# A selective-scan layer with its feed-forward: softplus in one ScalarE operation from PSUM, three slots for the scanned states, new places

**Trace summary.** How to read it: one execution, slowest core, us unless ns; L and a number is a source line. 1 busy time by engine, 2 the same in 40 slices (tenths; PEclk the granted TensorE clock), 3 DMA queues, 4 the chain that set the end, 5 groups by cost and what they waited for, 6 DMA issues and landing times.

```text
span 987.5 us, 14609 instructions
## 1 busy us (share of the span) xinstructions
PE 870.2 (88%) x4410; PEld 637.7 (65%) x4410; DVE 888.9 (90%) x1167; ACT 834.4 (84%) x1689; POOL 884.7 (90%) x431
## 2 busy tenths in 40 slices
PE   8297668999899989999899989999899989687996
PEld 3154445668756866668656767668666776566885
DVE  3498999999999899999999999999999899999930
ACT  3876777799789998899988998899988998799765
POOL 2499899998999999999999999999999999999920
PEclk9698788999999989999999999999999999899999
DMA  7345544554445636645456544555455443333201
GB/s 229 109 153 187 155 141 156 173 170 153 143 153 186 192 107 188 183 148 173 133 171 198 161 146 144 195 173 158 121 174 178 154 161 107 76 81 79 74 3 42
DMA packets 87582, 143.98 MB, mean 146 GB/s; under 512 B 11088, under 2 KB 24912, under 8 KB 87504
## 3 DMA queue, kind: packets, MB, share of 16 engines
q1 hardware_dynamic: 87232, 142.53, 46.2%
q10 hardware_dynamic: 272, 0.52, 0.1%
HBM read 138.30 MB, written 4.72 MB: 145 GB/s over the span
## 4 chain that ended last, share of the span: by engine, by line
POOL 35%; issue 23%; DVE 18%; ACT 12%; PE 11%; DMA 1%; DVEq 0%; POOLq 0%; ACTq 0%
POOL dbu L457 21%; POOL gg L470 9%; DVE dA L774 4%; DVE h L774 4%; PE pa L855 3%; PE pc L855 2%; POOL du L484 2%; ACT dA L569 2%; DVE gd L807 2%; PE y L866 2%; DVE dA L767 2%; PE pb L855 1%; POOL dbu L451 1%; DVE h L767 1%; ACT dev L506 1%
## 5 line engine op out<-in xcount | busy, mean ns | idle before, releaser
L457 POOL TENSOR_TENSOR dbu<-du,bbc 128x1024 f32<-128x1024 f32 x224 | 524.9, 2372 | 0.1
L569 ACT ACTIVATE dA<-delta,A 128x512 f32<-128x512 f32 x448 | 298.6, 686 | 72.5 <-DVE gd L807 35.8
L470 POOL TENSOR_TENSOR gg<-h,cbc 128x1024 f32<-128x1024 f32 x96 | 227.8, 2373 | 22.8 <-DVE h L774 21.6
L866 PE MATMUL y<-ident,gd 128*128 128x128 f32 x1280 | 187.0, 278 | 30.5 <-DVE gd L807 29.8
L807 DVE TENSOR_TENSOR gd<-dA,cbc 128x512 f32<-128x512 f32 x280 | 183.6, 679 | 11.6 <-PE y L866 11.6
L866 PEld LDWEIGHTS y<-ident,gd 128*128 128x128 f32 x1280 | 153.4, 144 | 62.0 <-DVE gd L807 33.9
L774 DVE TENSOR_TENSOR_SCAN dA<-dA,dbu 128x512 f32<-128x512 f32 x160 | 188.6, 1214 | 1.4 <-ACT dA L569 0.7
L774 DVE TENSOR_TENSOR_SCAN dA<-dA,state,dbu 128x512 f32<-128x512 f32 x120 | 148.4, 1274 | 0.1
L774 DVE TENSOR_TENSOR_SCAN h<-dA,dbu 128x512 f32<-128x512 f32 x96 | 113.0, 1209 | 7.7 <-ACT dA L569 7.3
L855 PE MATMUL pb<-x1T,w 128*128 128x256 f32 x416 | 103.7, 393 | 9.9 <-ACT hid L721 8.2
L855 PE MATMUL pb<-w,hid 128*128 128x256 f32 x480 | 109.9, 380 | 1.7 <-issue 1.2
(11 more groups left out here) (159 smaller groups left out, 1376.8 us busy)
## 6 DMA issues: line engine op xcount, KB each, us to landing
bbc<-bc_rows SPq DMA_DIRECT2D x224, 256.0 KB, 3.7
cbc<-bc_rows SPq DMA_DIRECT2D x224, 256.0 KB, 3.6
xT<-in_xT SPq DMA_DIRECT2D x8, 512.0 KB, 5.3
xz<-in_xT SPq DMA_DIRECT2D x8, 512.0 KB, 5.0
out<-y SPq DMA_DIRECT2D x16, 256.0 KB, 2.3
bbc<-bc_rows SPq DMA_DIRECT2D x32, 128.0 KB, 3.2
cbc<-bc_rows SPq DMA_DIRECT2D x32, 128.0 KB, 3.1
w<-in_w SPq DMA_DIRECT2D x2, 1024.0 KB, 8.7
```

The lines of the kernel that those rows point to most:

```text
L457: nc.gpsimd.tensor_tensor(dbu[:, t % DB_RING, :].rearrange("p (a l) -> p a l", a=2), du[:, slot_of(s, 2 * half)], bbc[:, t % B_RING, :].un ...
L470: nc.gpsimd.tensor_tensor(gg[:, j % GG_RING, :].rearrange("p (a l) -> p a l", a=parts), h[:, j % H_RING, :].rearrange("p (a l) -> p a l", ...
L569: nc.scalar.activation(dA[:, i % DA_RING, :], delta[:, slot_of(s, k), b, :], ACT.Exp, scale=A[:, k, n:n + 1]).then_inc(s_da, 1)
L866: step = nc.tensor.matmul(y[:, at[0], at[1]:at[1] + P], src[:, a * width + tb * P:a * width + (tb + 1) * P], ident[:], start=fresh, stop=T ...
```

**Timings so far.**

| | before |
|---|---|
| median of 3 runs | 989.91 us (989.45 to 990.65) |
| the profiled execution, its own time | 989.38 us |
| the profiled execution, its span | 987.5 us |
| VectorE busy, 300 to 400 and 500 to 600 us | 95.39 and 95.67 us of 100 |
| GpSimd busy, the same stretches | 96.47 and 97.15 us of 100 |
| TensorE busy, the same stretches | 95.05 and 94.28 us of 100 |
| ScalarE busy, the same stretches | 92.19 and 93.60 us of 100 |
| busy in the whole span: VectorE, GpSimd, TensorE, ScalarE | 888.9, 884.7, 870.2, 834.4 us |
| GpSimd's first `du` starts at | 35.31 us, after 22.90 us idle for `delta` |
| GpSimd's last `gg` ends at | 941.88 us |

**Reference program.**

```python
xz = x @ in_proj_w.T;  xs, z = split(xz)
u = silu(causal_conv(xs, taps=4) + conv_b)
dt_low, Bp, Cp = split(u @ x_proj_w.T)              # 16, 16, 16
dt = dt_low @ dt_proj_w.T + dt_proj_b
delta = softplus(dt + dt_proj_b)
A = -exp(A_log)
dA  = exp(delta * A[n])                             # for each state n
dBu = delta * u * Bp[n]
state = dA * state + dBu                            # along the sequence
y = sum_n state * Cp[n] + u * D
x1 = layernorm(x + (y * silu(z)) @ out_proj_w.T)
out = layernorm(x1 + relu(x1 @ w1.T + b1) @ w2 + b2)
```

**Change tried.** Softplus becomes one activation from the PSUM bank of the dt projection into `delta`. The logarithm's constants, the tile `sp_t`, six semaphores and the three VectorE operations go. The ring of states that GpSimd multiplies has three slots. All the tables of places have new numbers; the ones that the text speaks of are shown.

```diff
-DA_RING, DB_RING, H_RING, GD_RING, GG_RING, B_RING, C_RING = 3, 4, 2, 6, 2, 4, 4
+DA_RING, DB_RING, H_RING, GD_RING, GG_RING, B_RING, C_RING = 3, 4, 3, 6, 2, 4, 4
...
-XD_PE, XD_ACT = (17, 18), 29
-DT_PE, DT_ACT = (27, 27, 33, 37), (36, 36, 36, 37, 37, 41, 41, 42, 42, 46, 47, 48)
-DT_DVE, LN_ACT, DELTA_DVE = (35, 36, 41, 42, 42, 49, 49, 49), (52, 52), (50, 50, 51, 52)
-DU_GP = (54, 54, 54, 58)
+XD_PE, XD_ACT = (17, 18), 27
+DT_PE, DT_ACT = (29, 38, 45, 53), (45, 52, 52, 57)
+DU_GP = (50, 58, 60, 61)
...
-FIRST_DT_PE, FIRST_DT_ACT = (31, 48, 50, 60), (29, 35, 38, 39, 40, 43, 46, 46, 57, 50, 58, 63)
-FIRST_DT_DVE, FIRST_LN_ACT, FIRST_DELTA_DVE = (4, 9, 9, 15, 25, 41, 53, 58), (44, 66), (19, 21, 65, 65)
-FIRST_DU_GP = (32, 36, 70, 72)
+FIRST_DT_PE, FIRST_DT_ACT = (27, 41, 42, 53), (31, 37, 48, 52)
+FIRST_DU_GP = (7, 49, 51, 72)
...
-Z_PE, Z_ACT = (20, 21, 51, 53), (32, 32, 55, 61)
+Z_PE, Z_ACT = (21, 23, 49, 57), (32, 32, 63, 63)
...
-END_OUT_SP = (68, 90, 114, 125)
+END_OUT_SP = (87, 89, 94, 96)
...
-                    for v, at in due(s, q, DT_ACT, first=FIRST_DT_ACT):
-                        c, part = divmod(at, 3)
-                        m = KT * v + c
-                        at = slot_of(v, c)
-                        t = sp_t[:, c, :]
-                        if part == 0:
-                            act.wait_ge(s_dt, m + 1)
-                            if v:
-                                act.wait_ge(s_delta, KT * v)
-                            nc.scalar.activation(t, dt_bank(c), ACT.Abs).then_inc(s_t, 1)
-                            nc.scalar.activation(delta[:, at, c % 2, :], dt_bank(c), ACT.Relu).then_inc(s_t, 1)
-                        elif part == 1:
-                            act.wait_ge(s_t, 2 * m + 2)
-                            nc.scalar.activation(t, t, ACT.Exp, scale=-1.0).then_inc(s_te, 1)
-                        else:
-                            act.wait_ge(s_te, m + 1)
-                            nc.scalar.activation(dt_bank(c), t, ACT.Identity, bias=one[:, 0:1]).then_inc(s_w, 1)
-                    for v, pair in due(s, q, LN_ACT, first=FIRST_LN_ACT):
-                        act.wait_ge(s_te, KT * v + 2 * pair + 2 if v == 0 else KT * (v + 1))
-                        for c in (2 * pair, 2 * pair + 1):
...
-                            nc.scalar.activation(dt_bank(c), sp_t[:, c, :], ACT.Ln, bias=one[:, 0:1]).then_inc(s_ln, 1)
+                    for v, c in due(s, q, DT_ACT, first=FIRST_DT_ACT):
+                        act.wait_ge(s_dt, KT * v + c + 1)
+                        nc.scalar.activation(delta[:, slot_of(v, c), c % 2, :], dt_bank(c),
+                                             ACT.Softplus).then_inc(s_delta, 1)
...
-                    for v, at in due(s, q, DT_DVE, first=FIRST_DT_DVE):
...
-                            nc.vector.scalar_tensor_tensor(out=dt_bank(c), in0=dt_bank(c), scalar=1.0,
-                                                           in1=sp_t[:, c, :], op0=ALU.subtract,
-                                                           op1=ALU.subtract).then_inc(s_fix, 1)
...
-                            nc.vector.tensor_tensor(delta[:, at, c % 2, :], delta[:, at, c % 2, :], dt_bank(c),
-                                                    ALU.subtract).then_inc(s_spv, 1)
-                    for v, c in due(s, q, DELTA_DVE, first=FIRST_DELTA_DVE):
...
-                        nc.vector.scalar_tensor_tensor(out=delta[:, at, c % 2, :], in0=dt_bank(c), scalar=ln1[:, 0:1],
-                                                       in1=delta[:, at, c % 2, :], op0=ALU.subtract,
-                                                       op1=ALU.add).then_inc(s_delta, 1)
...
-                        if c >= 2 and v == 0:
-                            pe.wait_ge(s_delta, c - 1)
-                        elif c >= 2:
-                            pe.wait_ge(s_spv, KT * v + c - 1)
+                        if c >= 2:
+                            pe.wait_ge(s_delta, KT * v + c - 1)
```

More of the change, by code:

```diff
@@ L29 @@
 HALO = TAPS - 1
-DA_RING, DB_RING, H_RING, GD_RING, GG_RING, B_RING, C_RING = 3, 4, 2, 6, 2, 4, 4
+DA_RING, DB_RING, H_RING, GD_RING, GG_RING, B_RING, C_RING = 3, 4, 3, 6, 2, 4, 4
 POOL_STATES = (0, 3, 5, 8, 10, 13), (0, 3, 5, 8, 10, 13)
-X_PE, X_ACT = (0, 1, 4, 4), (4, 6, 12, 13)
-CONV_PE, U_ACT = (1, 1, 1, 2, 5, 8, 9, 11), (9, 9, 19, 19)
-XD_PE, XD_ACT = (17, 18), 29
-DT_PE, DT_ACT = (27, 27, 33, 37), (36, 36, 36, 37, 37, 41, 41, 42, 42, 46, 47, 48)
-DT_DVE, LN_ACT, DELTA_DVE = (35, 36, 41, 42, 42, 49, 49, 49), (52, 52), (50, 50, 51, 52)
@@ L43 @@
-DU_GP = (54, 54, 54, 58)
-FIRST_X_PE, FIRST_X_ACT = (11, 12, 12, 12), (3, 3, 3, 10)
+X_PE, X_ACT = (0, 0, 5, 5), (4, 6, 12, 13)
+CONV_PE, U_ACT = (0, 0, 0, 2, 6, 8, 8, 8), (10, 10, 19, 19)
+XD_PE, XD_ACT = (17, 18), 27
+DT_PE, DT_ACT = (29, 38, 45, 53), (45, 52, 52, 57)
+DU_GP = (50, 58, 60, 61)
+FIRST_X_PE, FIRST_X_ACT = (5, 7, 11, 12), (2, 4, 4, 10)
 FIRST_TAP_DVE = (0, 1, 2)
-FIRST_CONV_PE, FIRST_U_ACT = (15, 17), (6, 10, 13, 27)
-FIRST_DT_PE, FIRST_DT_ACT = (31, 48, 50, 60), (29, 35, 38, 39, 40, 43, 46, 46, 57, 50, 58, 63)
@@ L48 @@
-FIRST_DT_DVE, FIRST_LN_ACT, FIRST_DELTA_DVE = (4, 9, 9, 15, 25, 41, 53, 58), (44, 66), (19, 21, 65, 65)
-FIRST_DU_GP = (32, 36, 70, 72)
+FIRST_CONV_PE, FIRST_U_ACT = (13, 15), (4, 14, 21, 23)
+FIRST_DT_PE, FIRST_DT_ACT = (27, 41, 42, 53), (31, 37, 48, 52)
+FIRST_DU_GP = (7, 49, 51, 72)
 XT_SP, ROWS_SP, XZ_SP = 20, 36, 40
-Z_PE, Z_ACT = (20, 21, 51, 53), (32, 32, 55, 61)
-LAST_Z_PE, LAST_Z_ACT = (2, 3, 20, 20), (24, 24, 36, 36)
-UD_ACT, OPEN_PE, EV_ACT = (-19, -19), 3, (38, 39)
-YT_PE, GATE_DVE = (35, 36), (43, 44)
+Z_PE, Z_ACT = (21, 23, 49, 57), (32, 32, 63, 63)
@@ L57 @@
+LAST_Z_PE, LAST_Z_ACT = (1, 4, 25, 27), (26, 26, 38, 38)
+UD_ACT, OPEN_PE, EV_ACT = (-9, -19), 3, (40, 40)
+YT_PE, GATE_DVE = (35, 37), (43, 44)
 ACC_VE, ACC_POOL = 1, 4
[L59 to L81, removed]
-END_OUT_SP = (68, 90, 114, 125)
+O_PE, POW1_GP, N1_ACT = ((10, 10), (15, 16)), (24, 40), ((25, 26, 26), (39, 39, 42))
@@ new lines @@
+T_PE, T_ACT = (18, 39), ((27, 28, 28), (46, 46, 46))
+F1_PE, F1_ACT = ((23, 27, 29, 30), (42, 45, 46, 51)), ((32, 34, 36, 38), (48, 51, 53, 56))
+F2_PE = ((33, 33, 34, 34), (56, 57, 57, 59))
+POW2_GP, N2_ACT, OUT_SP = (77, 108), ((77, 93, 100), (110, 120, 126)), (104, 126)
+E1_ACT, E2_ACT = (20, 26), (44, 68)
+V1_ACT = ((22, 22, 24), (29, 36, 37))
+V2_ACT = ((49, 60, 76), (87, 93, 95))
+END_O_PE = ((8, 8), (10, 11), (44, 45), (82, 82))
+END_E1_ACT = (16, 20, 52, 88)
+END_V1_ACT = ((16, 16, 17), (20, 22, 31), (56, 58, 59), (92, 93, 93))
@@ new lines @@
+END_V2_ACT = ((48, 49, 51), (74, 78, 82), (110, 111, 115), (120, 120, 122))
+END_POW1_GP = (19, 33, 61, 89)
+END_N1_ACT = ((19, 20, 20), (34, 35, 43), (60, 61, 61), (94, 96, 99))
+END_T_PE = (22, 36, 57, 105)
+END_T_ACT = ((24, 24, 24), (45, 46, 46), (63, 66, 80), (102, 105, 110))
+END_F1_PE = ((22, 27, 28, 33), (42, 44, 45, 51), (61, 62, 65, 76), (107, 108, 108, 111))
+END_F1_ACT = ((28, 30, 33, 36), (48, 50, 53, 56), (71, 77, 82, 83), (104, 112, 115, 115))
+END_F2_PE = ((33, 33, 33, 33), (52, 52, 52, 53), (95, 95, 99, 100), (119, 123, 123, 123))
@@ L84 @@
+END_E2_ACT = (42, 65, 107, 120)
+END_POW2_GP = (65, 75, 107, 111)
+END_N2_ACT = ((73, 83, 100), (82, 102, 102), (115, 122, 123), (126, 126, 127))
+END_OUT_SP = (87, 89, 94, 96)
 TAP_TILES = KT - 1
@@ L206, in build @@
         diagW = sb("diagW", [P, KT, TAPS, P])
-        one = sb("one", [P, 1])
         mhalf = sb("mhalf", [P, 2])
         eps = sb("eps", [P, 1])
-        ln1 = sb("ln1", [P, 1])
         xT = sb("xT", [P, MT, L])
@@ L215, in build @@
         xd = sb("xd", [P, L])
-        sp_t = sb("sp_t", [P, KT, L])
         delta = sb("delta", [P, 3, 2, L])
@@ L270, in build @@
         s_dt = sem("s_dt")
[L271 to L276, removed]
         s_delta = sem("s_delta")
@@ L423, in _ @@
             nc.gpsimd.memset(ident[:], 0.0).then_inc(s_a, 1)
-            nc.gpsimd.memset(one[:], 1.0).then_inc(s_const, 1)
             nc.gpsimd.memset(mhalf[:], -0.5).then_inc(s_const, 1)
@@ L429, in _ @@
                                     pattern=[[-1, P]], channel_multiplier=1).then_inc(s_const, 1)
-            gp.wait_ge(s_const, 4)
+            gp.wait_ge(s_const, 3)
             gp.wait_ge(s_load, LOADS)
@@ L517, in normalize @@
                                      scale=rs[:, t:t + 1]).then_inc(s_out, 1)
-            act.wait_ge(s_const, 4)
+            act.wait_ge(s_const, 3)
             act.dma_start(winT[:, :, 0:DI], winT_d.rearrange("(c p) n -> p c n", p=P)[:, :, 0:DI]).then_inc(s_win, 16)
-            act.wait_ge(s_const, 4)
+            act.wait_ge(s_const, 3)
             act.wait_ge(s_alog, 16)
@@ L524, in _ @@
             link(nc.scalar.activation(A[:], A[:], ACT.Copy, scale=-1.0))
-            link(nc.scalar.activation(ln1[:], one[:], ACT.Ln))
             for s in range(-1, UNITS + 1):
@@ L620, in _ @@
                         act.wait_ge(s_xd, v + 1)
```

(18 more changed lines are left out.)

**Forecast.** GpSimd was taken to set the pace after VectorE's relief, its 26 us of waits bounding the loop's gain. 990 less 17 (loop) and 5 (head) gave 968, raised to 970 us for possible new waits; range 959 to 983.

**Outcome.** The edit saved 3.3% of the run time.

The kernel after took 956.29 us (median of 4 runs, 955.66 to 957.58) against 989.68 us of the kernel before in the same comparison: a ratio of 0.9669, 95% interval 0.9657 to 0.9681, so 33 us faster.

A forecast was written before the change was run, and what follows sets the result against it.

The forecast's parts named there:

- an allowance for new waits: Whole kernel: the sum of 968 us was raised to 970 because the new places may bring waits of their own.
- GpSimd sets the pace once VectorE is relieved: Loop: about 68 us of operations leave VectorE while GpSimd's work stays as it is, so GpSimd paces next.
- the gain in the loop is then bounded by GpSimd's own waits: Loop: no more than GpSimd's own waits there, 26 us, can come back.
- its three largest waits: GpSimd's waits in the loop, 19.4 us of them gg's for VectorE's scans, plus 3.6 and 3.0 us.
- two thirds of the bound would come: Loop: 17 of GpSimd's 26 us of waits were counted on as gain.
- The discount: Loop: only 17 of 26 us counted, since VectorE's scans would still come just ahead of GpSimd's gg.
- the head gains 5 us: Head: one activation a tile brings GpSimd's first du, at 35.31 us, some 5 us forward.
- the tail gives nothing: Behind GpSimd's last gg: about 46 us of projections, feed-forward and norm keep their work; no gain or loss.
- the third slot helps the scans along: Loop: scans still come just ahead of gg, though with a third slot for them; no separate size given.
- the relief alone makes the gain: Loop and head: work taken out brings 17 and 5 us; new places enter only as possible waits.
- ScalarE loses four of its five passes: ScalarE: the change takes four of its five passes; no time of its own in the sum.
- The way named to the other side: TensorE: dt and z projections wait for late softplus, 3.8 us in each of seven units, 27 us, giving 995; slower had chance 0.06.

**Why the prediction was right in direction and too small.**

The main cause of the 33 us: softplus in one activation takes operations of 68 us from VectorE (54 us of its busy time, as their records overlap) and some 60 us of busy time from ScalarE, and at the new places this takes most of GpSimd's waits out of the loop. GpSimd idled 31.0 us between its first and its last product of the scan before, 7.9 us after. The rest is the head, 9.1 us, less a tail 1.7 us longer. Both parts are needed, relief and places, with the tables of places that were run: with the work gone but the old places (and two slots) the kernel took 996.1 us; with the new places of the other work but the old chain 1045.8 us; with the new places and 57 us of VectorE's work put back 996.7 us; with 70 us of ScalarE's put back 983.1 us. How much of the last two losses is the work itself, and how much places that were not set for it, the runs do not part. Nor was the old chain run with places tuned anew for it, so what part of the 33 us such places would have brought without the new softplus stays open.

Against the 970 us forecast the time came out some 14 us lower: 9 us of that are the loop, 4 us the head and 2 us an allowance for new waits that was not needed, less the 1.7 us of the tail.

Point by point:

- That GpSimd sets the pace once VectorE is relieved, and that the gain in the loop is then bounded by GpSimd's own waits: right. It is busy for 99.6 of 100 us in the two stretches after. The bound was read as 26 us from its three largest waits between 60 and 940 us; over its whole loop it had idled 31.0 us, and 23.1 of these went. That the loop gained just 26.0 us is luck: the bound left out 5 us of idle time, its 3.6 us for the layer norm's `rs` did not go, and 2.9 us of the gain is busy time.
- That two thirds of the bound would come, 17 us: the mis-sized term of the sum, 26.0 us measured. The discount assumed that scans would still come just ahead of GpSimd; its waits for them fell from 23 to 3.4 us.
- That the head gains 5 us: mis-sized too, 9.1 us measured. From the start of ScalarE's copy of `xd`, from which the chain to `delta` starts, to GpSimd's first `du` it takes 2.6 us in place of 10.8, so 8.2 us; the copy itself started 1.9 us earlier, and the first `dbu` now stands behind three `du` and no longer two, which takes 1.0 us back. About 1.7 of the 1.9 us is no gain of the change: the first projection took 3.73 us before and 1.98 us after, and 3.62 us in the kernel after with two slots in place of three, whose head is the same. So some 7.4 us are the change's own, and the rest is TensorE's clock in these two executions, as the last section shows.
- That the tail gives nothing: 1.7 us lost. The three profiled kernels with the old places of the last units end 45.6 to 45.7 us behind GpSimd's last product, all six with the new ones 47.3 us, so these places cost it.
- That the third slot helps the scans along: wrong. With two slots the kernel took 955.8 us, with three 956.3.
- That the relief alone makes the gain, and the new places count only as a risk, for which 2 us were allowed: this step of the reasoning failed. With the old places the relief showed in the busy times and the kernel was 7 us slower than before, since ScalarE's table loads and the feed-forward fell between two `dA`.
- That ScalarE loses four of its five passes, but that this has no term in the sum: too short. 70 us of copies put back on ScalarE cost 27 us, so its relief is needed too. VectorE's waits for its `dA` grew from about 10 to 35 us in the middle of the span: VectorE, relieved, now stands for ScalarE.
- The way named to the other side, TensorE's z projection waiting for a late softplus: it exists, and did not act here. In the kernel after TensorE stood up to 5.0 us for softplus, and GpSimd's longest wait in the loop was 2.3 us, for the layer norm. With the delta chain's places new and all others old it did act: the wait passed through the feed-forward and `dA`, came to GpSimd as some 5 us in a unit, and the kernel took 1002.0 us.

**What to carry to other kernels.**

Where four engines are each over 90% busy and run fixed orders, bound a gain by all the idle time of the engine that will set the pace. Here its feeder lost 49 us of busy time, and 23 of the 31 us of idle time went; one case does not say what share to count on elsewhere. Work taken out shows in time only if the order fits it: the same code on the old places was slower than before. An activation whose function needs another table is priced by its pairs of loads (1.28 us each load here) and by what stands between the two outputs that the next engine waits for, not by its own 0.6 us.

**What the runs showed of the hardware.**

Softplus read from PSUM took 595 to 598 ns in the mean for 128x512, and Relu of the same bank into the same tile 595 to 596 ns before. The Trainium skill, in "ScalarE activation tables: per-element evaluation and per-set limits", section "What a function is on this engine", says that with the same operands an activation costs the same whichever table it reads; the trace agrees, by these two numbers.

With twelve more operations a unit put on VectorE, 128x512 and both inputs in SBUF, such an operation took between 656 and 7780 ns, 1577 ns in the mean, beside a GpSimd busy for 84% of the span: 35 of the 84 took at most 681 ns, the other 49 took 771 ns or more. With products put there that have one input in PSUM, such a product took 669 to 685 ns beside a GpSimd busy for 89%. The Trainium skill, in "GPSIMD Engine Reference", section "1. Specifications", names contention of GpSimd with VectorE instructions that have two SBUF inputs; the run agrees with 1577 against 677 ns, though it does not show which of the two waited in each case, and the two operations differ in kind. GpSimd lost little: the mean of its `dbu` rose from 2374 ns in the kernel after to 2409 ns.

The first projection of the kernel, four matmul records of 128x512, took 1.98 us in four profiled executions and 3.0 to 3.7 us in the five others. TensorE's granted clock tells them apart. In the four the trace's record of it begins ahead of the projection, at 4.7 to 5.2 us, at full speed. In three of the five, the kernel before among them, it begins only at 9.9 to 10.3 us; up to there these matmuls start some 0.85 us apart, and behind it 0.43 us. In the other two the granted clock was at 0.50, the lower of its two levels (1.2 and 2.4 GHz), from about 8 to 11.5 us, after TensorE had stood 2.1 us for the weights (1.0 to 1.6 us in the others), and the matmuls in that stretch start 0.85 us apart too. Two kernels with the same head, with two and with three slots, fall on either side, so nothing ties it to the change.
